# A graph network's last convolution: sums in place over two slots of x, ScalarE's norms moved behind the activation and the rounding

## What was changed

In the last convolution the sums are no longer written from x_in to mid. Two slots per kind, one in mid and one in x_in, take turns: x is loaded into a slot and the sum is written over it. The loads of x wait for the norm of the group two before, in place of the last sum. ScalarE's norms move from behind high_f to behind high_p, just ahead of activate_f. VectorE makes low_p before conv_p. The final stage's sums alternate between the same slots, and wait for the norm of two groups before. The loads' semaphores become pairs, and the first two loads are issued ahead of the loop. The diff, cut to its core:

```diff
@@ -164,6 +164,10 @@
         x_in = sb("x_in", [P, 2, QUAD, D])
         cross = sb("cross", [P, H, 2, CHUNKS])
         cross_rows = sb("cross_rows", [CH, 2, 2, H, P])
+
+        def norm_rows(kind, i):
+
+            return (mid, x_in)[i % 2][:, kind, :, :]
 
 
         def bank2(name):
...
@@ -490,12 +494,15 @@
                 keep_x(rows_p, j % 3, j, x_p_got, x_p_kept, group_of(j))
 
             def load_x_f(k):
-                wait(sp, f_mid, k)
-                sp.dma_start(x_in[:, 0, :, :], group_rows(x_slots, k)).then_inc(x_f_loaded, 16)
+                if k >= 2:
+                    sp.wait_ge(f_out, fused(LAST, k - 2) + 1)
+                sp.dma_start(norm_rows(0, k), group_rows(x_slots, k)).then_inc(x_f_loaded[k % 2], 16)
 
             def load_x_p(j):
-                wait(sp, p_mid, j)
-                sp.dma_start(x_in[:, 1, :, :], group_rows(x_slots, group_of(j))).then_inc(x_p_loaded, 16)
+                if j >= 2:
+                    sp.wait_ge(p_out, unit(LAST, j - 2) + 1)
+                sp.dma_start(norm_rows(1, j), group_rows(x_slots, group_of(j))).then_inc(
+                    x_p_loaded[j % 2], 16)
 
             def store_edges(n):
                 sp.wait_ge(e_updated, H * (n + 1))
...
@@ -548,12 +556,11 @@
                             store_f(n - 2)
                         if 0 < k < PLAIN:
                             store_p(m - 1)
-                        if k > 0:
+                        if k > 1:
                             load_x_f(k)
-                        if k < PLAIN - 1:
+                        if 0 < k < PLAIN:
                             load_x_p(k + 1)
                 if s == LAST:
-                    load_x_p(PLAIN)
                     store_f(fused(s, FUSED - 2))
                 next_s = s + 1
                 if next_s < FINAL:
...
@@ -1213,7 +1220,7 @@
                 for of, value in free:
                     wait(act, of, value)
                 for t in range(QUAD):
-                    last = nc.scalar.activation(to[:, t, :], mid[:, kind, t, :], ACT.Identity,
+                    last = nc.scalar.activation(to[:, t, :], norm_rows(kind, i)[:, t, :], ACT.Identity,
                                                 bias=ln_bias[:, kind, t:t + 1], scale=ln_rstd[:, kind, t:t + 1])
                 last.then_inc(done, 1)
...
@@ -1264,11 +1271,6 @@
                         if 0 < k < PLAIN:
                             dev_p(m - 1)
                     high_f(n)
-                    if s == LAST:
-                        if k > 1:
-                            norm_f(n - 2)
-                        if 0 < k < PLAIN:
-                            norm_p(m - 1)
                     if s < LAYERS and k + 1 < FUSED:
                         update_edges(n + 1)
                     if s < LAYERS and k + 2 < FUSED:
...
@@ -1281,6 +1283,11 @@
                         high_p(m + 1)
                     if plain and s < LAST:
                         rows_p_out(m, ps_b)
+                    if s == LAST:
+                        if k > 1:
+                            norm_f(n - 2)
+                        if 0 < k < PLAIN:
+                            norm_p(m - 1)
                     activate_f(n)
                 n, m = fused(s, FUSED - 1), unit(s, PLAIN)
                 scale_span(s)
...
@@ -1815,7 +1822,7 @@
                 done = (f_mid, p_mid)[kind]
                 dve.wait_ge(done, i + 1)
                 for t in range(QUAD):
-                    last = V.bn_stats(ln_stats[:, kind, t, :], mid[:, kind, t, :])
+                    last = V.bn_stats(ln_stats[:, kind, t, :], norm_rows(kind, i)[:, t, :])
                 last.then_inc(ln_counted[kind], 1)
                 dve.wait_ge(ln_counted[kind], i + 1)
                 wait(dve, ln_factored[kind], i)
...
@@ -1836,19 +1843,17 @@
 
             def conv_f(n):
                 k = n - FUSED * LAST
-                dve.wait_ge(x_f_loaded, 16 * (k + 1))
+                dve.wait_ge(x_f_loaded[k % 2], 16 * (k // 2 + 1))
                 dve.wait_ge(f_back, n + 1)
-                wait(dve, f_out, n)
-                V.scalar_tensor_tensor(out=mid[:, 0, :, :], in0=x_in[:, 0, :, :], scalar=2.0, in1=as_rows(ps_d),
+                V.scalar_tensor_tensor(out=norm_rows(0, k), in0=norm_rows(0, k), scalar=2.0, in1=as_rows(ps_d),
                                        op0=ALU.mult, op1=ALU.add).then_inc(f_mid, 1)
                 norm_known(0, k)
 
             def conv_p(m, ps):
                 j = m - UNITS * LAST
-                dve.wait_ge(x_p_loaded, 16 * (j + 1))
+                dve.wait_ge(x_p_loaded[j % 2], 16 * (j // 2 + 1))
                 dve.wait_ge(p_back, m + 1)
-                wait(dve, p_out, m)
-                V.scalar_tensor_tensor(out=mid[:, 1, :, :], in0=x_in[:, 1, :, :], scalar=2.0, in1=as_rows(ps),
+                V.scalar_tensor_tensor(out=norm_rows(1, j), in0=norm_rows(1, j), scalar=2.0, in1=as_rows(ps),
                                        op0=ALU.mult, op1=ALU.add).then_inc(p_mid, 1)
                 norm_known(1, j)
...
@@ -1928,10 +1933,10 @@
                             rows_f_out(n - 1)
                         else:
                             conv_f(n - 1)
+                    if k < PLAIN - 1:
+                        low_p(m + 1)
                     if plain and s == LAST:
                         conv_p(m, ps_b)
-                    if k < PLAIN - 1:
-                        low_p(m + 1)
                     if s < LAYERS - 1 and k == 10:
                         split_weights(s + 1)
                     if s == LAST and k == 10:
...
@@ -1972,8 +1977,8 @@
 
             def final_rows(kind, i, of, rows, slot):
                 done, normed, first = ((f_mid, f_out, FUSED), (p_mid, p_out, UNITS))[kind]
-                wait(dve, normed, first * FINAL + i)
-                V.scalar_tensor_tensor(out=mid[:, kind, :, :], in0=as_rows(of), scalar=0.0, in1=rows[:, slot, :, :],
+                wait(dve, normed, first * FINAL + i - 1)
+                V.scalar_tensor_tensor(out=norm_rows(kind, first + i), in0=as_rows(of), scalar=0.0, in1=rows[:, slot, :, :],
                                        op0=ALU.max, op1=ALU.add).then_inc(done, 1)
                 norm_known(kind, first + i)
```

More of the change, by code:

```diff
@@ L357, in gnn_kernel @@
         bn_row, bn_row_out, bias_made = sem("bn_row"), sem("bn_row_out"), sem("bias_made")
-        x_f_loaded, x_p_loaded = sem("x_f_loaded"), sem("x_p_loaded")
+        x_f_loaded, x_p_loaded = slots("x_f_loaded", 2), slots("x_p_loaded", 2)
         f_mid, p_mid = sem("f_mid"), sem("p_mid")
@@ L521, in layer @@
                 if s == LAST:
-                    load_x_p(0)
-                    load_x_f(0)
+                    for k in range(2):
+                        load_x_p(k)
+                        load_x_f(k)
                 if s < LAYERS:
```

## The program it belongs to

```python
def gine_conv(x, e, src, dst, W, b):             # 50000 nodes, 25000 edges, 256 features, float32
    m = relu(x[src] + e)
    aggr = segment_sum(m, dst, num_segments=x.shape[0])
    return relu((x + aggr) @ W + b)

h = x
for i in range(4):
    h = gine_conv(h, e, src, dst, W_conv[i], b_conv[i])
    e = relu(e @ W_edge[i] + b_edge[i])
    h = batch_norm(h, gamma[i], beta[i])
h = gine_conv(h, e, src, dst, W_conv[3], b_conv[3]) + x    # the last convolution
y = layernorm(x + h)                                        # so: layernorm(2 * x + conv)
out = layernorm(y + relu(y @ W + segment_sum((y @ M)[src], dst)))   # the final stage
```

## The kernel as it stood

| | us |
|---|---|
| median of 3 runs | 5157.1 (5149.41 to 5158.82) |
| the profiled execution | 5155.71 |
| its span in the trace | 5154.0 |
| last convolution, first to last fused sum (mid, L1842) | 3501.7 to 4334.0 |
| final stage, first to last fused sum (mid, L1976) | 4384.4 to 5124.0 |

### One profiled run, no edit

One profiled execution on the slowest core, in us unless ns is written; L12 is line 12 of the kernel. 1 busy time (PEld: TensorE's weight loads), 2 busy tenths in 40 slices (PEclk: granted clock), 3 DMA queues, 4 the chain that ended last, 5 costly groups with the idle time before them and its releaser, 6 DMA issues.

```text
span 5154.0 us, 81419 instructions
## 1 busy us (share of the span) xinstructions
PE 4495.5 (87%) x27711; PEld 3848.6 (75%) x27711; DVE 3906.7 (76%) x8457; ACT 3116.1 (60%) x5092; POOL 2243.1 (44%) x2231
## 2 busy tenths in 40 slices
PE   5366999998999998999999999987777776998987
PEld 2115888887888887888887888876666665888876
DVE  8996767666888887888878888868877875555554
ACT  0204667665777775777766777756666664445454
POOL 0205777775555542222213222213222221677776
PEclk9698999999999999999999999999998998999999
DMA  0105888885777766777767777766766664455553
GB/s 23 50 1 195 302 301 305 306 304 206 256 258 257 255 237 213 255 256 257 256 210 237 256 256 256 258 216 228 247 238 241 246 242 164 158 173 173 174 168 131
DMA packets 360064, 1129.13 MB, mean 219 GB/s; under 512 B 65713, under 2 KB 92050, under 8 KB 359394
## 3 DMA queue, kind: packets, MB, share of 16 engines
q1 hardware_dynamic: 257154, 862.14, 47.3%
q0 software_dynamic: 102496, 261.75, 16.5%
HBM read 655.05 MB, written 468.60 MB: 218 GB/s over the span
## 4 chain that ended last, share of the span: by engine, by line
PE 47%; POOL 20%; DVE 13%; issue 11%; ACT 7%; DMA 2%; SPq 0%; DVEq 0%; POOLq 0%; ACTq 0%
PE ps_c L383 8%; PE ps_c L385 8%; PE ps_c L384 8%; POOL got L652 7%; POOL out_nodes L712 7%; PE ps_a L827 6%; PE ps_b L857 6%; PE ps_d L834 5%; POOL rows_p L652 3%; POOL rows_f L652 3%; PE ps_b L834 3%; ACT res_p L1216 2%; ACT res_f L1216 1%; DVE zp_low L1777 1%; DVE mid L1851 1%
## 5 line engine op out<-in xcount | busy, mean ns | idle before, releaser
L652 POOL DMA_INDIRECT got<-nodes,src_row x1000 | 1042.7, 1043 | 2140.0 <-PE ps_b L857 1569.7
L857 PE MATMUL ps_b<-same,got 128*128 128x128 f32 x4800 | 593.3, 277 | 35.5 <-DMA got<-nodes,src_row 16.6
L857 PEld LDWEIGHTS ps_b<-same,got 128*128 128x128 f32 x4800 | 565.2, 193 | 41.4 <-issue 28.0
L1171 ACT ACTIVATE out_f<-ps_c,bias 128x512 f32<-128x512 f32 x500 | 343.6, 689 | 387.3 <-PE ps_c L385 387.1
L383 PE MATMUL ps_c<-zf_high,wc_high 128*128 128x512 f32 x1000 | 436.1, 436 | 6.6 <-DVE zf_low L1770 6.6
L1128 ACT CAST zf_high<-z_f 128x512 fp32r<-128x512 f32 x500 | 299.3, 622 | 214.1 <-DVE z_f L1755 212.0
L383 PE MATMUL ps_c<-zp_high,wc_high 128*128 128x512 f32 x980 | 412.0, 420 | 18.3 <-DVE zp_low L1810 14.9
L1784 DVE BATCH_NORM_STATS2 stats<-out_f 128x6 f32<-128x504 f32 x400 | 273.3, 685 | 189.0 <-ACT out_f L1171 188.9
L384 PE MATMUL ps_c<-zf_low,wc_high 128*128 128x512 f32 x1000 | 413.1, 413 | 0.0
L385 PE MATMUL ps_c<-zf_high,wc_low 128*128 128x512 f32 x1000 | 412.3, 412 | 0.0
L834 PE MATMUL ps_b<-ident,out_p 128*128 128x128 f32 x1920 | 260.1, 280 | 169.1 <-ACT out_p L1162 169.1
(11 more groups left out here) (343 smaller groups left out, 11673.5 us busy)
## 6 DMA issues: line engine op xcount, KB each, us to landing
nodes<-res_f SPq DMA_DIRECT2D x250, 512.0 KB
rows_f<-nodes SPq DMA_DIRECT2D x250, 512.0 KB, 5.4
nodes<-res_p SPq DMA_DIRECT2D x245, 512.0 KB, 2.7
rows_p<-nodes SPq DMA_DIRECT2D x245, 512.0 KB
edge_t<-e_out SPq DMA_DIRECT2D x200, 512.0 KB, 3.3
ein<-edge_t SPq DMA_DIRECT2D x200, 512.0 KB, 5.4
x_in<-x_slots SPq DMA_DIRECT2D x99, 512.0 KB, 4.4
ein<-in_edge SPq DMA_DIRECT2D x50, 512.0 KB, 7.5
```

Source lines behind the costliest of these rows:

```text
L652: nc.gpsimd.indirect_dma_start(out=to, out_offset=None, in_=table, in_offset=bass.IndirectOffsetOnAxis(ap=index, axis=0)).then_inc(done, 16)
L857: last = nc.tensor.matmul(ps_b[:, h, c * P:(c + 1) * P], got[:, n % 3, c, h * P:(h + 1) * P], same[:, c, :], start=True, stop=True)
L1171: nc.scalar.activation(out_f[:, ho, :], ps_c[:, ho, :], ACT.Relu, bias=bias[:, ho:ho + 1]).then_inc(f_active, 1)
```

## On the chip

Faster: a run takes 3.0% less time than it did.

The changed kernel takes 5001.82 us (median, 4999.96 to 5004.86) against 5156.31 us for the kernel before: a ratio of 0.970, 95% interval 0.969 to 0.972, or 154.5 us less. I had forecast 78 us less; the range ended at 5050 us.

What follows compares the result with a forecast made beforehand. A loop across engines bounded the last convolution at 17.2 us an iteration; VectorE's 13.7 plus 1.8 idle gives 15.5, 1.7 less, 80 us in 47 iterations. Predicted 5078 us, between 5050 and 5125.

Steps and rivals of the forecast that it cites:

- this loop, 17.2 us an iteration: Last convolution: a loop across engines, through ScalarE's norms and VectorE's plain sums, sets 17.2 us an iteration; no engine is full.
- VectorE's 13.7 us of work as the new floor: Last convolution: with norms and plain sums moved, VectorE's own work of 13.7 us an iteration becomes the floor.
- no gain in the final stage: Final stage: two slots bring nothing, as GpSimd issues scatters and gathers without waiting for the norms.
- nothing in the layers before: Layers ahead of the last convolution: untouched by the change.
- The way to a loss that the forecast named: Last convolution: late norms stay on a ScalarE loop, half-clock products delay transposes; 17.5 us an iteration, 5172 us; slower 0.05.
- the idle time that VectorE keeps: Last convolution: half of VectorE's 3.4 us idle time an iteration goes, leaving 1.8 us above its 13.7 us of work.
- for the returned rows and between dependent steps stay: Last convolution: VectorE's waits for returned rows and between dependent steps remain, within the 1.8 us an iteration kept.
- The wait for the plain rows: Last convolution: VectorE's 1.34 us idle before the plain sums (mid, L1851) goes.
- TensorE's clock was named as a risk: Last convolution: TensorE's granted clock of 0.91 is a risk, its second product now standing closer to the path.

## Looking back

### Why the prediction was right in direction and too small

**The main cause.** Before, one iteration of the last convolution was held by a loop across ScalarE, TensorE and VectorE, with two long pieces in it: ScalarE's two norms (4.1 us) ahead of the activation of the messages, and VectorE's plain sum and statistics ahead of zp_low, the low halves of the plain rows, which TensorE needs before its next transposes. The chain that ended last in the kernel before (start, us, what) goes round once in 17.18 us and holds both:

```profile
4001.75 0.03 ACT res_f L1216
...
4003.83 1.97 ACT res_p L1216 x4
4005.80 0.95 ACT got L1151
4006.74 0.98 ACT out_p L1162 x2
...
4009.20 1.23 DVE mid L1851
...
4012.28 1.30 DVE zp_low L1777 x2
...
4013.62 1.11 PE ps_a L827 x8
...
4018.93 0.03 ACT res_f L1216
```

With both moved out, and a second slot so that the late norms hold up no sum, an iteration falls from 16.99 to 13.92 us, VectorE's own work being 13.6 us of it (97.7% busy between 3600 and 4000 us). 49 iterations of 3.07 us are 150 of the measured 154.5 us. That VectorE is the floor now, and was not before, was shown by giving it 70 us of extra statistics: they cost 62.5 us in the changed kernel and 5.4 us in the kernel before.

**Right: where the change acts and what becomes the floor.** The forecast named this loop, 17.2 us an iteration, VectorE's 13.7 us of work as the new floor, no gain in the final stage, and nothing in the layers before. The final stage, from its first fused sum to its last, took 739.6 us before (4384.4 to 5124.0) and takes 741.8 us after (4227.0 to 4968.8): GpSimd fills it. The way to a loss that the forecast named, a loop through the norms in their new place, did not come about: VectorE waits nowhere for ScalarE for long enough to be listed between 3600 and 4100 us.

**Wrong: the idle time that VectorE keeps.** The forecast said that of VectorE's 3.4 us of idle time an iteration half would stay, since the waits "for the returned rows and between dependent steps stay", and so came to 13.7 + 1.8 = 15.5 us and 80 us in all (half of 3.4 is 1.7, and 160.11 of 200 us is 13.8 us an iteration; the sum is the same). What stays is 13.92 - 13.60 = 0.32 us. The waits of VectorE in the kernel before, between 3600 and 4100 us (total us, times, longest us):

```profile
DVE mid L1851 <- issue: 42.7, 29, 2.2
...
DVE z_f L1755 <- PE ps_b L857: 31.2, 55, 0.9
...
DVE mid L1842 <- PE ps_d L834: 19.4, 29, 0.7
```

And in the changed kernel, in the same window:

```profile
DVE x_in L1848 <- PE ps_d L841: 2.6, 4, 0.7
...
DVE z_f L1762 <- PE ps_b L864: 0.6, 3, 0.2
```

The wait for the plain rows (42.7 / 29 = 1.5 us an iteration; the view calls it issue, but the sum at 4009.20 us starts 0.1 us after TensorE's last transpose of out_p has ended) went as forecast. The waits for the message sums (31.2 / 29 = 1.1 us) and for the fused rows (19.4 / 29 = 0.7 us) were taken for latencies that stay. They were parts of the same loop: VectorE was early because the others were late, and once VectorE is the last to be ready, the others' results lie waiting when it comes. With either order put back alone, VectorE's waits for the message sums stay (58.3 us and 27.0 us between 3600 and 4000 us). 1.8 - 0.32 = 1.48 us an iteration kept wrongly, times 49, is 73 us, nearly the whole error of 76 us.

The Trainium skill, in Perfetto Trace Analysis, section Identifying the Most-Contended Engine, says that for VectorE the share of busy time is a fair measure of how close a kernel is to its limit. The trace after agrees (97.7%, and added work shows); in the trace before, the busiest engine by that measure stood at 80% and was not the limit.

**Not seen: the two moves need each other.** The forecast priced the change as one and did not ask what either part brings. With the norms moved and the slots doubled, but the plain sums left ahead of zp_low, the kernel took 5145.24 us, 9 us less than before. With zp_low ahead and the slots doubled, but the norms left ahead of the messages, it took 5120.64 us, 34 us less. Together they give 154 us, not 43. With both orders but one slot it took 5204.57 us, 50 us more than before, since VectorE waited 4.3 us an iteration for the late norm to leave its slot. No run had two slots with both old orders; VectorE's waits in the kernel before show none for a slot.

Either move alone gives little because another loop of nearly the same length takes over. With the plain sums left ahead of zp_low, it runs between VectorE and TensorE and holds no norm: zp_low, the next transposes, the message sums, the plain group's product, the transposes of the fused product back to rows, the fused sum, the plain sum with its statistics, and zp_low again after 17.04 us. With the norms left ahead of the messages, it runs through ScalarE and TensorE and holds no plain sum: the norms, out_p, its transposes, the fused product, the next transposes, z_f, and the norms again, after 16.8 us in most iterations; zp_low is ready more than 3 us before TensorE comes to it.

**TensorE's clock was named as a risk, and it rose.** The forecast feared half-clock products near the path. The granted clock of the stage rose from 0.91 to 0.98 or 0.99 instead, as TensorE's waits shrank: before, it stood idle 3.3 us an iteration ahead of out_p's transposes, now 1.2 us (96.3 us in 29 waits, 41.1 us in 35). The gain did not come from the higher clock by itself. In the kernel before, a stretch of five iterations ran at a granted clock of 1.00 (the third number from the end) and still took 17.17 us each:

```profile
3575.00:3661.00 86.00, 60.70 (x403) 52.52 (x402) 69.50 (x175) 57.70 (x106) 22.22 (x20) 1.00 0.71 245
```

```profile
3643.89 1.22 DVE L1851 SCALAR_TENSOR_TENSOR mid<-x_in,ps_b 128x1024 f32<-128x1024 f32 x1 [1.30 <-issue]
...
3661.05 1.22 DVE L1851 SCALAR_TENSOR_TENSOR mid<-x_in,ps_b 128x1024 f32<-128x1024 f32 x1 [1.30 <-issue]
```

A half-clock product alone cost nothing there, since it ended just ahead of zp_low: the iteration from 4018.93 us, at half clock for part of it, took 17.17 us. Where the half clock reached out_p's transposes (1.94 us instead of 1.06) it cost up to 0.9 us, 18.06 us from 3799.89 to 3817.95. Over all plain sums of the stage, what lies above 17.17 us adds up to about 9 us, so a higher clock by itself could have given the kernel before about 9 of the 154 us (an estimate from its trace).

With one order put back, the clock is on the path. With the plain sums put back ahead of zp_low, transposes and message sums behind a wait of 3.1 us took 1.97 and 2.43 us instead of 1.03 and 1.96 us, 1.4 of the 3.1 us that this order costs an iteration; with the norms put back, it was 1.3 of 2.9 us. In the changed kernel, too, an iteration behind a half-clock stretch took 14.70 us (from 3895.41 us) instead of 13.92, but few did. So the clock makes each half of the change worth less alone. How much of the gain would be left if the clock stayed low in the changed kernel was not tried.

The Trainium skill, in TensorE: Matmul & The Clock Gate, section Loop structure matters more than you think, says that a long wait for a DMA between matmuls puts TensorE back to its lower rate. The traces agree in part, for waits for other engines: with the plain sums put back, all transposes listed behind the 3.1 us wait between 3600 and 4000 us ran at half clock (418 ns or more instead of 272), but in the kernel before a wait of 3.3 us was followed by full clock in the five iterations above.

### What to carry to other kernels

When no engine is full, count the work of the busiest engine in one iteration and take that as the time to which an opened loop can fall; short waits of that engine elsewhere in the iteration need not stay, since they may belong to the same loop. Look for all long pieces of the loop before moving one, and for the loop that takes over when one is gone: here, with the second slot, either move alone gave 9 or 34 us, both gave 154 us. Moving work to later needs a buffer that lives as long, or the wait comes back somewhere else.

### What the runs showed of the hardware

With a spare tile of 96 bytes a partition ahead of other tiles in memory, the unchanged layers took 22 us longer. These rows are groups of TensorE in a stretch of an unchanged layer, 2000 to 2700 us, with count, busy us and mean ns; first with the tile in the middle, then with it at the end:

```profile
L388 PE MATMUL ps_c<-zf_high,wc_high 128*128 128x512 f32 x193 | 80.3, 416 | 0.0
...
L390 PE MATMUL ps_c<-zf_high,wc_low 128*128 128x512 f32 x194 | 76.9, 397 | 0.0
```

```profile
L388 PE MATMUL ps_c<-zf_high,wc_high 128*128 128x512 f32 x196 | 80.6, 411 | 1.3 <-DVE zf_low L1778 1.3
...
L390 PE MATMUL ps_c<-zf_high,wc_low 128*128 128x512 f32 x196 | 76.7, 391 | 0.0
```

The same matmuls take 416 and 397 ns instead of 411 and 391 ns, at the same clock of 1.00, and TensorE is busy 99% of this stretch. VectorE's busy time in it differs as well, 602.5 against 592.1 us. That the moved addresses are the reason is only inferred: the two kernels differ in nothing else, but they ran on two chips. Two other kernels run on the first one's chip, with the same program in these layers, reached bn_std at 3463.8 and 3462.8 us, so the chip is not the reason. Which operand's address matters was not tried.
